# Delta, B and C from the gelu's rows by weights folded on the chip, in an eight-core language-model tower

**Profiler page.** How to read it: one execution, slowest core, us unless ns; L and a number is a source line. 1 busy time by engine, 2 the same in 40 slices (tenths; PEclk the granted TensorE clock), 3 DMA queues, 4 the chain that set the end, 5 groups by cost and what they waited for, 6 DMA issues and landing times.

```text
span 163.1 us, 2882 instructions; the slowest of 8 cores (159.1 to 163.1 us)
## 1 busy us (share of the span) xinstructions
PE 140.7 (86%) x1003; PEld 117.3 (72%) x1003; DVE 132.0 (81%) x274; ACT 108.8 (67%) x220; POOL 99.0 (61%) x96
## 2 busy tenths in 40 slices
PE   7699979499989988888999999769878999979570
PEld 3275839375756966788999999769877898967350
DVE  6730765999899699998998998999399649997793
ACT  3011262026966997999999999997844387296960
POOL 5874000700200699999999999998999933743100
PEclk9956999969999999999999999969999999999998
DMA  1541680000620000022212210221120000000302
GB/s 18 134 44 19 182 281 18 0 0 8 182 75 12 0 2 2 20 75 72 72 28 64 64 64 16 72 81 52 42 56 15 0 0 6 0 0 0 101 0 96
DMA packets 8019, 8.05 MB, mean 49 GB/s; under 512 B 2802, under 2 KB 5348, under 8 KB 8004
## 3 DMA queue, kind: packets, MB, share of 16 engines
q1 hardware_dynamic: 7460, 7.82, 16.8%
q0 software_dynamic: 256, 0.03, 0.8%
q10 hardware_dynamic: 288, 0.01, 0.1%
HBM read 7.00 MB, written 0.85 MB: 48 GB/s over the span
## 4 chain that ended last, share of the span: by engine, by line
PE 42%; DVE 23%; ACT 17%; POOL 6%; issue 6%; DMA 3%; DVEq 0%; SPq 0%; ACTq 0%; POOLq 0%
PE banks L1508 14%; PE banks L1530 8%; POOL w L390 6%; DMA vint<-in_var_int 3%; PE banks L1368 3%; ACT w L828 3%; PE banks L1349 2%; ACT abar L819 2%; PE banks L1344 2%; PE banks L1358 2%; PE banks L1538 2%; DVE e L1211 2%; DVE up L1327 2%; DVE up L1255 1%; DVE banks L1211 1%
## 5 line engine op out<-in xcount | busy, mean ns | idle before, releaser
L1508 PE MATMUL banks<-bidiag,w 128*128 128x129 f32 (+1 forms) x384 | 51.7, 281 | 5.6 <-DVE e L1211 4.0
L1508 PEld LDWEIGHTS banks<-bidiag,w 128*128 128x128 f32 x384 | 47.6, 195 | 9.1 <-issue 3.3
L612 POOL TENSOR_TENSOR e<-e,c_wide 128x512 f32<-128x512 f32 x32 | 40.9, 1314 | 5.8 <-DVE e L1211 5.8
L1211 DVE TENSOR_TENSOR_SCAN e<-banks,abar 128x512 f32<-128x512 f32 x32 | 38.6, 1209 | 4.8 <-PE banks L1508 3.3
L390 POOL TENSOR_TENSOR w<-s,bc 128x768 f32<-128x768 f32 x18 | 27.5, 1540 | 10.2 <-DVE w L384 10.1
L1530 PE MATMUL banks<-ident,e 128*128 128x128 f32 x192 | 27.9, 278 | 2.5 <-DVE lnd L1231 2.5
L1530 PEld LDWEIGHTS banks<-ident,e 128*128 128x128 f32 x192 | 22.9, 144 | 2.6 <-DVE lnd L1231 2.6
L1211 DVE TENSOR_TENSOR_SCAN banks<-banks,abar 128x512 f32<-128x512 f32 x16 | 19.4, 1213 | 1.2 <-PE banks L1508 0.9
L828 ACT ACTIVATE w<-s,bc 128x192 f32<-128x192 f32 x48 | 17.8, 442 | 0.9 <-PE banks L1508 0.9
L555 POOL TENSOR_SCALAR rstd<-mv 128x4 f32<-128x4 f32 x4 | 0.8, 194 | 25.3 <-DVE mv L974 15.0
L819 ACT ACTIVATE abar<-xT_lo,abias 128x512 f32<-128x512 f32 x16 | 11.4, 711 | 0.1
(11 more groups left out here) (227 smaller groups left out, 262.9 us busy)
## 6 DMA issues: line engine op xcount, KB each, us to landing
c_wide<-c_rows SPq DMA_DIRECT2D x32, 128.0 KB, 2.9
out_h<-xn SPq DMA_DIRECT2D x4, 192.0 KB, 2.0
w2raw<-in_ffn_w2T SPq DMA_DIRECT2D x1, 576.0 KB, 7.5
e<-in_var_ids SPq DMA_DIRECT2D x2, 256.0 KB
wraw_lo<-in_ffn_w1T SPq DMA_DIRECT2D x1, 384.0 KB, 4.1
aa_row<-in_alpha_a SPq DMA_DIRECT2D x1, 384.0 KB, 6.6
wraw_hi<-in_ffn_w1T SPq DMA_DIRECT2D x1, 192.0 KB, 4.7
feat<-in_tok_table,tok_sb POOLq DMA_INDIRECT x8
```

The source lines that it names most:

```text
L612: pool.tensor_tensor(e[:, tile % ER, :], e[:, tile % ER, :], c_wide[:, group % CR, :], ALU.mult).then_inc(weighed_by_pool, 1)
L1211: nc.vector.tensor_tensor_scan(e[:, tile % ER, :] if r < TG - 1 else v_bank(tile), v_bank(tile), abar[:, tile % AR, :], 0.0, ALU.add, ALU. ...
L1508: last = nc.tensor.matmul(v_bank(tile)[:, j * P:j * P + cols], w[:, group % WR, j, r].rearrange("p a d -> p (a d)"), bidiag[:, 0:cols], st ...
```

**Old kernel.**

| | us |
|---|---|
| time, median of 3 runs (lowest to highest) | 166.24 (165.23 to 168.46) |
| the profiled execution's own time | 164.86 |
| its span on the slowest core (core 3) | 163.1 |
| spans of the 8 cores | 159.1 to 163.1 |
| PE busy | 140.7 (86%) |
| DVE busy | 132.0 (81%) |
| ACT busy | 108.8 (67%) |
| POOL busy | 99.0 (61%) |

**Reference program.**

```python
x = layernorm(feat) * ln_gamma + ln_beta               # 37 features, with running sums over the sequence
h = scale * (gelu(x @ W1 + b1) @ W2 + b2)              # hidden 64, width 192
z = layernorm(h)                                       # the attention block's x
bc = z @ W_bc; B_sel, C_sel = bc[..., :16], bc[..., 16:]
delta = softplus(z @ W_dt @ W_dtp + b_dt)              # W_dt: 192x48, W_dtp: 48x192
delta = delta * rsqrt(mean(delta * delta) + 1e-6) * rms_scale
delta = soft_clamp(delta, 0.0001, 10.0)
A = -exp(A_log); half = 0.5 * delta * A
A_bar = (1 + half) / (1 - half); B_bar = sqrt(delta) * B_sel / (1 - half)
x_in = 0.5 * (z + z of the token before)
state = scan(A_bar, B_bar * x_in)                      # over the 512 tokens, 192 x 16 states
h = h + sum(C_sel * state) + D_param * z
xq = round(clip(layernorm(h) / mean(alpha_a1), -8, 7))
wq1 = round(clip(w1 / alpha_w1, -8, 7))                # 768x192; wq2 from w2 likewise
x1 = clip(gelu((xq @ wq1.T) * alpha_w1 * mean(alpha_a1) + b1), -10, 10)
hq = round(clip(x1 / mean(alpha_a2), -8, 7))
h = h + (hq @ wq2.T) * alpha_w2 * mean(alpha_a2) + b2
```

**Modification.**

- W_dt and W_dtp are multiplied on the chip once, set beside W_bc, and multiplied from the left by W2 with its rows' mean taken off. The result `wf` (65 x 224) takes the gelu's rows straight to the raw delta input, B and C. Taking the mean off is linear; the factor rstd of a row is applied to the product by VectorE in `delta_input`, with b_dt.
- `turn_x`, the old projections, the copies of turned rows and of `bcdtT` are gone. C alone is turned (`turn_c`) for its store.
- The second sequence's running sums, its feature normalisation, `weigh_soft` of the first sequence and the scaling of the FFN weights are on GpSimd; both gelus stand ahead of the first sequence's softplus on ScalarE.
- Of the FFN weights' passes, raising and rounding are on ScalarE and clipping is on VectorE, inside the second sequence's scans. `normalize_h0` of the second sequence and `sum_bc` are inside VectorE's first scans.
- The loads are reordered: rows and scales ahead of the FFN weights.

```diff
...
+        wdtT = abar[0:R, 0, 0:D]
+        wdtp = abar[0:R, 1, 0:D]
+        wcat_lo, wcat_hi = abar[:, 2, 0:XW], abar[0:DH, 3, 0:XW]
+        w2cT_lo, w2cT_hi = abar[:, 4, 0:H + 1], abar[0:DH, 4, P:P + H + 1]
+        step_in = [t.rearrange("p k t -> p (k t)")[:, 0:JB * D].rearrange("p (j d) -> p j d", j=JB)
+                   for t in (abar[:, AR - 2:AR, :], e[:, ER - 2:ER, :])]
...
-                    ("dve", 0): (("softplus", 1), ("sum_bc_last", 1), ("weigh_soft", 1)),
+                    ("dve", 0): (("softplus", 1), ("weigh_soft", 1)),
+                    ("dve", 1): (("normalize_h0", 1),),
+                    ("dve", 3): (("sum_bc", 0), ("sum_bc", 1)),
+                    ("act", 28): (("raise_weight", 0),),
+                    ("act", 29): (("raise_weight", 1),),
+                    ("act", 32): (("round_weight", 0),),
+                    ("act", 33): (("round_weight", 1),),
+                    ("act", 36): (("raise_weight", 2),),
+                    ("act", 41): (("round_weight", 2),),
+                    ("dve", 30): (("clip_weight", 0),),
+                    ("dve", 31): (("clip_weight", 1),),
+                    ("dve", 38): (("clip_weight", 2),),
...
-                    ("pe", 0): (("add_neighbours_last", 0), ("add_neighbours_last", 1)),
+                    ("pe", 2): (("add_neighbours_last", 0), ("add_neighbours_last", 1)),
...
-            load(wx_lo[:, 0:2 * N], W_bc[0:P, :], k_attn)
-            load(wx_hi[:, 0:2 * N], W_bc[P:D, :], k_attn)
-            load(wx_lo[:, 2 * N:2 * N + R], W_dt[0:P, :], k_attn)
-            load(wx_hi[:, 2 * N:2 * N + R], W_dt[P:D, :], k_attn)
-            sp.wait_ge(k_blank, WDTP_BLANK)
-            load(wdtp[2 * N:2 * N + R, :], W_dtp, k_attn)
-            load(wdtp[XR:XR + 1, :], b_dt, k_attn)
+            load(wdtT, W_dtT, k_fold)
+            load(wdtp, W_dtp, k_fold)
+            load(wcat_lo[:, D:XW], W_bc[0:P, :], k_fold)
+            load(wcat_hi[:, D:XW], W_bc[P:D, :], k_fold)
+            load(b_dt_row[:, :], b_dt[0:1, :].broadcast_to([P, D]), k_attn)
...
             def store_c(b):
-                sp.wait_ge(dtbc_done, b + 1)
-                sp.dma_start(c_rows[b], bcdtT[b][N:2 * N, :]).then_inc(c_stored[b], 16)
+                sp.wait_ge(c_turned_last if b else c_turned, 1)
+                sp.dma_start(c_rows[b], cT[b][:, :]).then_inc(c_stored[b], 16)
...
-            for step, b in ((rstd_of_h0, 0), (rstd_of_features, 1), (rstd_of_h0, 1)):
-                step(b)
+            def running(b):
+                pool.wait_ge(gathered[b], 16 * JB)
+                pool.wait_ge(specials_done, 2)
...
+                pool.tensor_tensor(
+                    run[b][:, :, 2:2 + 2 * NF].rearrange("p j (a f) -> p j a f", a=2),
+                    feat[b][:, :, NT:NT + NF].unsqueeze(2).broadcast_to([P, JB, 2, NF]),
+                    run[b][:, :, 0:2].unsqueeze(3).broadcast_to([P, JB, 2, NF]), ALU.mult)
+                pool.tensor_tensor(
+                    run[b][:, :, 2 + 2 * NF:CW].rearrange("p j (a f) -> p j a f", a=2),
+                    select[b][:, :, NF:SEL].unsqueeze(2).broadcast_to([P, JB, 2, NG]),
+                    run[b][:, :, 0:2].unsqueeze(3).broadcast_to([P, JB, 2, NG]), ALU.mult).then_inc(run_last, 1)
+            def normalize_features(b):
+                pool.wait_ge(rstd1_done, 2 * (b + 1))
+                for j in range(JB):
+                    last = pool.tensor_scalar(xhat[b][:, j, :], feat[b][:, j, :], mv1[b][:, j, 0:1], rstd1[b][:, j:j + 1],
+                                              ALU.subtract, ALU.mult)
+                last.then_inc(xhat_last, 1)
+            def weigh_soft(b):
+                pool.wait_ge(k_attn, 16 * ATTN_LOADS)
...
+                pool.tensor_tensor(lnd[b][:, :, :], soft[b][:, :, :], rms_row[:, :].unsqueeze(1).broadcast_to([P, JB, D]),
+                                   ALU.mult).then_inc(delta_done, 1)
+            raw = wraw_lo[:, :], wraw_hi[:, :]
+            def scale_weight(part):
+                if part == 2:
...
+                    pool.tensor_tensor(w2raw[:, :, :], w2raw[:, :, :], raw2_row[:, :].unsqueeze(1).broadcast_to([P, FC, D]),
+                                       ALU.mult).then_inc(k_prep, 1)
...
+                pool.tensor_tensor(raw[part], raw[part], inv_w1_row[0:(P, DH)[part], :], ALU.mult).then_inc(k_prep, 1)
+            running(LAST)
+            rstd_of_features(LAST)
+            normalize_features(LAST)
+            rstd_of_h0(0)
+            scale_weight(0)
+            scale_weight(1)
+            weigh_soft(0)
+            rstd_of_h0(LAST)
+            scale_weight(2)
...
+            def copy_fold(_):
+                act.wait_ge(fold_mm, 1)
+                nc.scalar.copy(wcat_lo[:, 0:D], v_ps[:, 1, 0:D])
+                nc.scalar.copy(wcat_hi[:, 0:D], v_ps[0:DH, 1, D:2 * D])
+                nc.scalar.copy(w2cT_lo, v_ps[:, 0, P:P + H + 1])
+                nc.scalar.copy(w2cT_hi, v_ps[0:DH, 0, 2 * P:2 * P + H + 1]).then_inc(k_folded, 1)
+            def copy_wf(_):
+                act.wait_ge(wf_mm, 1)
+                nc.scalar.copy(wf[:, :], v_ps[0:H + 1, 1, 0:XW]).then_inc(wf_done, 1)
+            def copy_h0_half(b, a):
+                act.wait_ge(h0_mm, 2 * b + a + 1)
+                if b == LAST:
+                    act.wait_ge(stat2_done, 3 + a)
+                nc.scalar.copy(h0[b][:, 2 * a:2 * a + 2, :].rearrange("p j d -> p (j d)"),
+                               pre[b][:, a, 0:2 * D]).then_inc(h0_done, 1)
...
-            def copy_xT(b):
-                act.wait_ge(xT_mm, 2 * b + 1)
-                nc.scalar.copy(xT_lo[b][:, :], pre[b][:, 0, :]).then_inc(xT_done, 1)
+                    copy_h0_half(b, a)
...
+            def copy_c_last(b):
+                act.wait_ge(c_mm, 2)
+                nc.scalar.copy(cT[b][:, :], pre[b][0:N, 0, :]).then_inc(c_turned_last, 1)
...
-            def copy_dtbc(b):
-                act.wait_ge(dtbc_mm, b + 1)
-                nc.scalar.copy(bcdtT[b][0:XR, :], pre[b][0:XR, 0, :]).then_inc(dtbc_done, 1)
             def softplus(b):
...
-                    act.wait_ge(pre_mm, 2 * b + a + 1)
...
-                    last = nc.scalar.activation(part, pre[b][:, a, 0:2 * D], ACT.Exp)
-                last.then_inc(soft_log, 1)
-                nc.scalar.copy(bc[b][:, :, :], pre[b][:, 0, 2 * D:2 * D + JB * 2 * N].rearrange(
-                    "p (j n) -> p j n", j=JB)).then_inc(bc_done, 1)
+                    act.wait_ge(pre_done, 2 * b + a + 1)
+                    part = slice(2 * a, 2 * a + 2)
+                    nc.scalar.activation(soft[b][:, part, :], step_in[b][:, part, :], ACT.Exp).then_inc(soft_log, 1)
...
             def softplus_log(b):
-                act.wait_ge(soft_log, 2 * b + 1)
-                nc.scalar.activation(soft[b][:, :, :], soft[b][:, :, :], ACT.Ln, bias=1.0).then_inc(soft_log, 1)
+                for a in range(2):
+                    part = slice(2 * a, 2 * a + 2)
+                    act.wait_ge(soft_log, 4 * b + a + 1)
+                    nc.scalar.activation(soft[b][:, part, :], soft[b][:, part, :], ACT.Ln, bias=1.0).then_inc(soft_log, 1)
...
-            for step, b in ((copy_variables, 0), (copy_variables, 1), (rstd_of_features, 0), (copy_alpha, 0),
-                            (load_gelu, 0), (copy_xhatT, 0), (hidden, 0), (copy_h0, 0), (copy_xT, 0), (copy_xhatT, 1),
-                            (copy_dtbc, 0), (hidden, 1), (load_logarithms, 0), (softplus, 0), (softplus_log, 0), (copy_h0, 1),
-                            (sum_squares, 0), (rms_of_delta, 0), (clamp_exp, 0), (copy_xT, 1), (clamp_log, 0), (copy_dtbc, 1),
-                            (square_root, 0), (softplus, 1), (softplus_log, 1), (load_gelu, 0), (copy_first_lndT, 0)):
+            for step, b in ((copy_variables, 0), (copy_variables, 1), (copy_fold, 0), (rstd_of_features, 0), (copy_alpha, 0),
+                            (load_gelu, 0), (copy_xhatT, 0), (hidden, 0), (copy_wf, 0), (copy_h0, 0), (copy_xhatT, 1),
+                            (hidden, 1), (load_logarithms, 0), (softplus, 0), (softplus_log, 0), (sum_squares, 0), (rms_of_delta, 0),
+                            (copy_h0_last, 0), (clamp_exp, 0), (clamp_log, 0), (first_root, 0), (copy_h0_last, 1),
+                            (first_root, 1), (softplus, 1), (softplus_log, 1), (load_gelu, 0), (copy_first_lndT, 0)):
...
+            def raise_weight(part):
+                raw = (wraw_lo[:, :], wraw_hi[:, :], w2raw[:, :, :])[part]
+                act.wait_ge(k_prep, part + 1)
+                nc.scalar.activation(raw, raw, ACT.Relu, bias=-QN).then_inc(k_raised, 1)
+            def round_weight(part):
+                raw = (wraw_lo[:, :], wraw_hi[:, :], w2raw[:, :, :])[part]
+                act.wait_ge(k_clipped, part + 1)
+                nc.scalar.activation((wq1_lo[:, :], wq1_hi[0:DH, :], wq2[:, :, :])[part], raw, ACT.Copy,
+                                     bias=QN - MAGIC).then_inc(k_ffn, 1)
...
```

(160 more changed lines are left out.)

133 lines of the change are left out of this document (63 added, 70 removed).

**After the run.** The edit cost 4.4% of the run time.

The changed kernel takes 173.25 us (171.53 to 173.82) where the kernel before, run beside it, takes 165.74 us: 1.044 of it, with a 95% interval of 1.030 to 1.058. It is slower by about 7.5 us. The forecast was 160.7 us. Medians in this document are over all runs, ratios over those alone in which neither half of the chip's cores was slowed at a lower granted clock.

A forecast was written before the change was run, and what follows sets the result against it. The prediction took one long chain, from the first batch's normalising to ScalarE's exponential, to bound the kernel where the change acts. From 166.2 us it took 9 us and added 3.5 us: about 160.7 us, range 156.5 to 165.2 us.

The forecast's parts named there:

- the sum: Whole kernel: 166.2 us before, less 9 us gained up to the first abar, plus 3.5 us charged, about 160.7 us.
- 3.5 us given back: Second batch's scans: ScalarE's weight passes and VectorE's added work, partly hidden, were charged 3.5 us in all.
- The chain in the front: Front, up to the second gelu: dropped turn, copy, projection and VectorE weight work make it ready about 7.5 us earlier.
- The first abar near 47 us: Front, behind the table load: dropped copies and projection waits save about 1.5 us more; first abar 9 us early.
- VectorE's added work in the scans: Scans: a normalisation, a sum and three clips add about 3.5 us on VectorE, partly in its idle time.
- ScalarE's passes: Second batch's scans: four weight passes before h1's quantising cost about 3.5 us at 92% busy; two later are hidden.
- The rival: Scans: clips behind late ScalarE, GpSimd's work and TensorE's lower clock lose over 9 us; about 170 us, chance 0.08.

**Why the prediction was wrong.**

The main cause: VectorE's instructions that read and write SBUF alone were held while GpSimd ran, and the change had put several of them into the scans. A clip of a 128x768 weight took 3.41 us instead of 0.55 us. The second sequence's softplus took 3.49 us instead of 0.99 us, because its second operand had moved from PSUM to SBUF; with that operand back in PSUM it took 0.99 us again. VectorE runs its list in order, so the scans stood behind them. With the held softplus and normalisation reading PSUM, the two clips left out, and one late load counted apart, the kernel took 0.984 (0.975 to 0.994) of the kernel before, instead of 1.044 (1.030 to 1.058). In that run the first seven scans took 4.8 us less than in the changed kernel, the 31st to the 32nd 4.4 us less, and the first scan came 3.7 us earlier; the first two are the holds and the clips' own 1 us, the third is the load. The single edits fit this by the distances between scans, but their ratios overlap with that of the changed kernel or nearly do: 1.033 (softplus from PSUM), 1.024 (no clips), 1.022 (load apart). No run took GpSimd's work away.

In terms of the sum, a gain of 9 us and 3.5 us given back were forecast. Measured were 3.8 us of gain at the first scan and 11.9 us lost in the scans.

- **The chain in the front would shrink, and ScalarE's table load would start near 32 us.** Right. It started at 31.55 us instead of 39.37 us.
- **The first abar near 47 us, 9 us earlier.** Wrong: 51.86 us, 4.3 us earlier. The step that failed is the one from the table load to the abar, which I took as 15 us where it had been 16.8 us, and which measured 20.3 us. The change had put the load of the D_param row behind the FFN weights, and left it in the group of loads that VectorE waits for in the front. VectorE stood idle 3.75 us for it. With this row counted apart the first scan was 3.6 us earlier and the kernel at 1.022 of before. And GpSimd's scaling of the FFN weights, which I counted as free since it left VectorE, ran from 33.89 to 37.46 us and stretched the normalisation beside it to 2.85 us, against 1.26 us elsewhere in the same run. Its scaling of the last weight, from 43.34 to 45.97 us, stretched a pair of VectorE products of 128x768 to 2.61 us, against 1.83 us before the change. What GpSimd's scaling costs by itself was not run.
- **VectorE's added work in the scans, about 3.5 us, partly hidden.** This is the term that turned the sign. The work was sized as if it kept the lengths that it has beside an idle GpSimd or with an operand in PSUM. From the first to the seventh scan 6.4 us were lost, from the 31st to the 32nd 4.4 us. Without the two clips the second distance was 1.7 us, as before the change. Of the 6.4 us, 2.9 us lie between the first two scans, where the held softplus stands; 1.2 us are the moved normalisation, which was not held there; and 2.4 us lie before the fifth scan, where ScalarE waited for TensorE's late sums.
- **ScalarE's passes would cost what they last where it is 92% busy.** Partly right. With the holds gone, moving four of them (3.2 us) to the front took 0.9 us off the scans. It was a small term, and the first scan came 2.1 us later for it.
- **The rival: late clips behind ScalarE, GpSimd's new work and a low clock, about 170 us.** Its result was nearer than the forecast, and its chance was given as 0.08. But its reason for the clips was wrong. With ScalarE's raise of the weights moved to the front, the clip merely started sooner, took 4.71 us and ended with GpSimd. The low clock is real: TensorE was 4% busy from 55 to 60 us and then at 0.50 of full speed, so the neighbour sums came late and ScalarE stood idle 4.76 us for them. The held softplus made TensorE's idle time longer, but it isn't needed for the low clock. In the run that took 0.984 of the kernel before, where the softplus was not held, TensorE was busy 1.88 us from 50 to 55 us and its clock was at 0.50 from 55 to 60 us too. The distance from the 4th to the 5th scan fell from 4.1 to 2.5 us there (1.7 us before the change). What the low clock costs by itself was not separated.

The Trainium skill has a rule for this. Its page "SBUF — State Buffer", section "Who interferes with whom", says that VectorE and GpSimd share one pair of SBUF ports, and that a VectorE instruction with two SBUF inputs contends with a GpSimd instruction that reads SBUF, as one in a 2-port mode (which tensor_scalar can enter) does with any of GpSimd's; with at most one SBUF input outside these modes it doesn't. The traces agree: the softplus took 3.49 us with two SBUF inputs and 0.99 us with one. The same section of the Trainium skill says that the side that comes second "fully blocks" for the whole instruction of the other. The softplus fits this, as each of its two instructions ended 0.41 us after one w did. The clip was held longer: the one that took 4.71 us was held over the rest of a pair of products, a w of 1.46 us and a product of 1.25 us, and ended only when GpSimd had nothing to do.

**What to carry to other kernels.**

Before work is moved onto VectorE beside a busy GpSimd, look at where its operands are: with one operand in PSUM the softplus kept its length here, and with all in SBUF it waited for the end of GpSimd's current instruction, the clip for the end of GpSimd's whole run of work. An operand moved from PSUM to SBUF is such a change too, even if the instruction stays in its place. A semaphore that counts a group of loads waits for the last of them, so a reordering of loads needs a look at every step that waits for the group.

**What was not expected of the hardware.**

- The held clip did not come in between two GpSimd instructions that followed each other closely. It ended 0.42 us after the end of GpSimd's last one in the changed kernel (109.27 against 108.85), and 0.43 us with the raise in the front (108.36 against 107.93). The clip that started 1.2 us sooner behind its scan took 1.3 us longer. On all 8 cores of the four kernels that hold it there (changed, softplus from PSUM, raise in the front, load apart) this clip took 2.8 to 4.7 us and ended 0.41 to 0.43 us after GpSimd's last instruction.
- The held softplus and normalisation did come in between. Each of the two softplus instructions ended 0.41 us after a w did, and GpSimd went on to its next w (the softplus ended at 57.31, the w's at 60.79). The two held instructions of the normalisation ended 0.12 us after a w. Why the clip fared worse stays open.
- GpSimd paid too. The w's beside the held softplus and the product behind it took 1.79, 1.78 and 2.18 us instead of 1.47 us. The last of the three is no loss of the change, as it took 2.19 us before too. After the clip it stood idle 2.23 us for the very scan that was behind it. So both engines lose, one after the other.
